# Experts on two token halves, each on its own half of TensorE's rows and columns, with twelve result buffers

**Profile.** The page is one execution under the profiler, slowest core; times in us unless marked ns, Lnnn a source line. Parts: engine busy times, 40 slices in busy tenths (PEclk is TensorE's granted clock), DMA queues, the critical chain, the costliest instruction groups (busy, mean ns, idle before and its releaser), DMA issues.

```text
span 1206.7 us, 17563 instructions
## 1 busy us (share of the span) xinstructions
PE 891.3 (74%) x4403; PEld 565.0 (47%) x4403; DVE 599.9 (50%) x1461; ACT 527.9 (44%) x999; POOL 575.7 (48%) x591
## 2 busy tenths in 40 slices
PE   7877715327558888988889868888788676999934
PEld 4623503124435444544545435445454444777823
DVE  5955704307855454545454534545444334555546
ACT  5544301104335454544444534445444334555547
POOL 3400367571005655555656564656565743444443
PEclk9788956658769998898989988999889978999965
DMA  8700301112233333333333323334333232666548
GB/s 173 127 9 1 109 24 62 41 63 78 102 113 115 102 119 96 113 102 108 105 106 109 111 93 97 114 101 122 92 114 101 76 102 88 217 209 209 186 167 252
DMA packets 74557, 133.60 MB, mean 111 GB/s; under 512 B 16117, under 2 KB 48046, under 8 KB 74512
## 3 DMA queue, kind: packets, MB, share of 16 engines
q1 hardware_dynamic: 54800, 111.29, 29.5%
q0 software_dynamic: 19712, 21.82, 6.6%
HBM read 99.67 MB, written 29.71 MB: 107 GB/s over the span
## 4 chain that ended last, share of the span: by engine, by line
PE 57%; issue 16%; DVE 10%; another core or an unknown queue 7%; ACT 7%; DMA 1%; DVEq 1%; POOL 0%; ACTq 0%; SPq 0%; POOLq 0%
PE bank L1377 27%; PE bank L1391 15%; DVE conv_all L1150 3%; PE bank L1279 3%; PE bank L1356 3%; ACT y_and_rows L752 3%; ACT conv_all L719 2%; PE bank L1403 2%; PE bank L1293 2%; PE bank L1219 2%; PE bank L1298 1%; PE bank L1333 1%; ACT quant_tmp L659 1%; PE bank L1224 1%
## 5 line engine op out<-in xcount | busy, mean ns | idle before, releaser
L557 POOL DMA_INDIRECT result_rows<-conv_all,dest_now x272 | 271.6, 999 | 386.2 <-DVE dest_now L1158 317.7
L1377 PE MATMUL bank<-xT_hi_lo,w 128*128 128x512 f32 (+1 forms) x748 | 309.0, 413 | 105.2 <-DVE conv_all L1150 92.2
L1150 DVE TENSOR_TENSOR conv_all<-conv_all,bank 128x512 f32<-128x512 f32 x340 | 222.9, 684 | 286.8 <-PE bank L1377 122.3
L719 ACT ACTIVATE conv_all<-bank 128x512 f32<-128x512 f32 (+1 forms) x408 | 235.4, 596 | 290.9 <-PE bank L1377 187.2
L549 POOL DMA_INDIRECT expert_rows<-y_and_rows,slot_all x256 | 248.6, 971 | 174.8 <-DVE slot_all L1031 98.0
L1377 PE MATMUL bank<-xT_lo_hi,w 128*128 128x512 f32 (+1 forms) x748 | 288.1, 385 | 0.0
L1377 PEld LDWEIGHTS bank<-xT_hi_lo,w 128*128 128x128 f32 x748 | 144.8, 194 | 210.7 <-DVE conv_all L1150 119.6
L1391 PE MATMUL bank<-conv_all,w 128*64 128x512 f32 (+1 forms) x680 | 209.0, 651 | 22.1 <-issue 8.3
L1377 PEld LDWEIGHTS bank<-xT_lo_hi,w 128*128 128x128 f32 x748 | 145.5, 195 | 20.8
L1391 PEld LDWEIGHTS bank<-conv_all,w 128*64 128x64 f32 x680 | 57.8, 155 | 123.5 <-issue 119.9
L1157 DVE TENSOR_REDUCE conv_all<-bank 128x256 f32<-128x512 f32 x68 | 46.9, 690 | 98.3 <-remote 70.1
(11 more groups left out here) (258 smaller groups left out, 1073.4 us busy)
## 6 DMA issues: line engine op xcount, KB each, us to landing
w<-expert_w SPq DMA_DIRECT2D x68, 704.0 KB
w<-expert_w SPq DMA_DIRECT2D x68, 192.0 KB
conv_all<-expert_rows SPq DMA_DIRECT2D x56, 132.0 KB
expert_w<-w_stacked SPq DMA_DIRECT2D x8, 704.0 KB
result_rows<-conv_all,dest_now POOLq DMA_INDIRECT x272
w_split<-expert_w SPq DMA_DIRECT2D x6, 704.0 KB
w_stacked<-expert_w SPq DMA_DIRECT2D x6, 704.0 KB
x_all<-in_x SPq DMA_DIRECT2D x16, 256.0 KB, 4.2
```

Of the source, the lines that this page charges most:

```text
L557: nc.gpsimd.indirect_dma_start(yout, bass.IndirectOffsetOnAxis(ap=destc[v][:, g:g + 1], axis=0), yrow[v][:, g, :], None, bounds_check=2 * ...
L719: nc.scalar.activation(sbuf[k % 3][0:m, :], h1_ps[k % 3][0:m, :], ACT.Silu).then_inc(silu_rdy, 1)
L1150: V.tensor_tensor(hbuf[k][0:m, :], sbuf[k % 3][0:m, :], h3, ALU.mult).then_inc(mul_rdy, 1)
L1377: ins = mm(ps[k % 3][:, rows_], wbuf[i][u][:, 128 * c:128 * c + 128], xT[p][u][:, rows_], start=p == 0, stop=p == 1)
```

**Old kernel.**

| | before |
|---|---|
| median of 3 runs | 1207.51 us (1195.08 to 1208.4) |
| profiled execution, its time | 1208.56 us |
| its span | 1206.7 us |
| mean granted clock of TensorE | 0.848 |
| PE / DVE / ACT / POOL busy | 74% / 50% / 44% / 48% |
| chain that ended last: PE / issue / DVE / ACT | 57% / 16% / 10% / 7% |

**Task.**

```python
x = x + conv_block(channel_norm(x))
t = tokens(x)                                   # [16384, 64]
n = layernorm(t)
probs = softmax(n @ router_w.T)                 # 8 experts
g, e = top_k(probs, 2); g = g / (g.sum() + 1e-9)
h = silu(n @ w1[e].T) * (n @ w3[e].T)           # hidden 682
y = h @ w2[e].T
out = t + sum_over_2(g * y)
```

**Modification.** The hidden products are no longer made of high and low parts in float32r. A tile is two halves of 256 tokens: the channels of half A lie on partitions 0 to 63, those of half B on 64 to 127, and each half is multiplied in float32 with weights that stand on the same partitions. One transpose turns 128 rows of A together with 128 of B, so a tile has two transposes each way and not four. The down products put half A on columns 0 to 63 and half B on 64 to 127. The high and low split of the weights and of the rows is gone; the padding rows are stored by SyncE and not scattered by GpSimd; the ring of result buffers has twelve and not four; 110 rows and then 4 (not 100 and 3.2) are scattered ahead of each tile's results; and the rows of a tile are asked for right ahead of its weights.

```diff
-    ROWS_AHEAD, ROWS_PER_TILE = 100, 3.2
+    ROWS_AHEAD, ROWS_PER_TILE = 110, 4.0
+    RING = 12
@@ SyncE, the tiles
-                if j + 2 in FULL:
-                    scattered(SNAPS[FULL.index(j + 2) + 1])
-                load_rows(j + 2, j % 2)
+                if j in FULL:
+                    scattered(SNAPS[FULL.index(j) + 1])
+                load_rows(j, j % 2)
+                load_weights(j, j % 2)
+                if j - 2 < E:
+                    pad(j - 2)
@@ GpSimd
             def scatter_y(j, v):
                 wait_apart(pool, yr_sb, j + 3)
+                if j >= 4:
+                    wait_apart(pool, y_out[v], 64 * (j // 4))
@@ ScalarE
             def silu(j, k):
-                act.wait_ge(h1_rdy, KT * j + k + 1)
-                nc.scalar.activation(sbuf[k % 3][0:m, :], h1_ps[k % 3][0:m, :], ACT.Silu)
+                act.wait_ge(ha_rdy, KT * j + k + 1)
+                act.wait_ge(hb_rdy, KT * j + k + 1)
+                nc.scalar.activation(sbuf[k % 3][0:m, :].rearrange("p (i n) -> p i n", i=2),
+                                     h_ps[k % 3][0:m, :, 0:TH], ACT.Silu)
             def copy_xT(j, u):
-                nc.scalar.activation(xT[0][u][:], turn_ps[:], ACT.Copy)
-                nc.scalar.activation(xT[1][u][0:C, :], turn_ps[C:2 * C, :], ACT.Copy)
-                nc.scalar.activation(xT[1][u][C:2 * C, :], turn_ps[0:C, :], ACT.Copy)
+                nc.scalar.activation(xT[u][:], turn_ps, ACT.Copy)
@@ VectorE
-                c(V.tensor_copy(hl[u][:, :, 0, :].bitcast(F32R), xr))
-                V.tensor_tensor(hl[u][:, :, 1, :], xr, hl[u][:, :, 0, :], ALU.subtract)
+                V.tensor_copy(xpair[u], xrow[u][:, :, 0:C].rearrange("p (h q) c -> p q h c", h=2))
             def rows_out
-                V.tensor_reduce(yrow[v], turn_ps[:].rearrange("p (g h c) -> p g c h", g=4, h=2), AX.X, ALU.add)
-                V.tensor_copy(destc[v][:], dest_all[:, bass.ds(j, 1), :].rearrange("p a g -> p (a g)"))
+                V.tensor_copy(yrow[r].rearrange("p (h q) c -> p q h c", h=2),
+                              out_ps.rearrange("p (q h c) -> p q h c", q=2, h=2))
@@ TensorE, up
-                for ps, c, rdy in parts:
-                    for i in range(1 + two):
-                        rows_ = slice(TH * i, TH * i + (T >> two))
-                        for p in range(2):
-                            ins = mm(ps[k % 3][:, rows_], wbuf[i][u][:, 128 * c:128 * c + 128], xT[p][u][:, rows_],
-                                     start=p == 0, stop=p == 1)
+                w, xa, xb_ = wbuf[u], xT[u][0:C, :], xT[u][C:2 * C, :]
+                for i, b in enumerate((b1, b3)):
+                    a_ = mm(h_ps[k % 3][:, 0, TH * i:TH * i + TH], w[0:C, b], xa, start=True, stop=True)
+                    b_ = mm(h_ps[k % 3][:, 1, TH * i:TH * i + TH], w[C:2 * C, b], xb_, start=True, stop=True)
+                a_.then_inc(ha_rdy, 1)
+                b_.then_inc(hb_rdy, 1)
@@ down
-                for e in range(1 + two):
-                    rows_ = slice(TH * e, TH * e + (T >> two))
-                    for i in range(k, k + 2):
-                        h = 64 * (i % 2)
-                        ins = mm(y_ps[h:h + 64, rows_], w2buf[e][u][:, i, :], hbuf[i][:, rows_],
-                                 start=i < 2 and e == 0, stop=i >= KT - 2 and e == two)
+                for i in range(k, k + 2):
+                    for h in range(2):
+                        ins = mm(y_ps[C * h:C * h + C, :], w2buf[h * two][u][:, i, :],
+                                 hbuf[i][:, TH * h:TH * h + TH], start=i == 0, stop=i == KT - 1)
@@ rows_out
-                for g in range(4):
-                    ins = nc.tensor.transpose(turn_ps[:, 128 * g:128 * g + 128], ysb[u][:, 128 * g:128 * g + 128],
+                for q in range(2):
+                    ins = nc.tensor.transpose(out_ps[:, 128 * q:128 * q + 128], ysb[u][:, 128 * q:128 * q + 128],
                                               ident[:])
```

More of the change, by code:

```diff
@@ L58, in conv_moe_kernel @@
     KT = HT + 1
-    WST = (2 * HT + 1) * 128
+    TAIL = HT * 128
+    WST = 2 * TAIL + 128
+    TAIL3 = 64
     LV = len(SNAPS)
-    TAIL3 = 64
     assert NS == 16 and C == 64 and E == 8 and KT == 6 and HR <= 64 and NT % 4 == 0
@@ L76, in sem @@
             return ctx.enter_context(nc.semaphore(name))
-        bank = [ctx.enter_context(nc.psum_tensor(f"bank{i}", [128, 512], F32)) for i in range(8)]
+        banks = [ctx.enter_context(nc.psum_tensor(f"banks{i}", [128, 2, 512], F32)) for i in range(4)]
+        bank = [banks[i // 2][:, i % 2, :] for i in range(8)]
         ident = sb("ident", [128, 128])
@@ L155, in conv_moe_kernel @@
         tmap = sb("tile_map", [1, 4, 128], I32)
[L156 to L161, removed]
+        ends = sb("region_ends", [1, E], I32)
+        wr = sb("w13_rows", [128, HT, 2, C])
+        wt = sb("w13_tail", [HR, 2, C])
         wr2 = sb("w2_rows", [C, HID])
-        wsp = sb("w13_split", [128, 2 * HT + 1, 2, C], F32R)
-        wstk = sb("w13_stacked", [128, WST], F32R)
+        wstk = sb("w13_stacked", [128, TAIL + 128])
         w2s = sb("w2_stacked", [128, KT, C])
-        wbuf = [[sb(f"w13_{u}", [128, WST], F32R)[:, :] for u in range(2)]]
+        wbuf = [sb(f"w13_{u}", [128, WST]) for u in range(2)]
         w2buf = [[sb(f"w2_{u}", [128, KT, C])[:, :, :] for u in range(2)]]
-        wbuf.append([wsp[:, :, :, :].rearrange("p t d c -> p (t d c)"), wstk[:, :]])
         w2buf.append([yb[:, u * KT * C:(u + 1) * KT * C].rearrange("p (k c) -> p k c", k=KT) for u in range(2)])
@@ L190, in conv_moe_kernel @@
         xrow = [carve(4, ROW) for u in range(2)]
-        hl = [carve(4, 2, C) for u in range(2)]
+        xpair = [carve(2, 2, C) for u in range(2)]
         sbuf = [carve(T) for u in range(3)]
@@ L445, in load_weights @@
                     if not first and i == 0:
-                        sp.wait_ge(h1_rdy, KT * j - KT)
-                    sp.dma_start(wbuf[i][u].bitcast(F32), wsc[bass.ds(exp, 128), :]).then_inc(wt_in[i][u], 16)
+                        sp.wait_ge(ha_rdy, KT * j - KT)
+                        sp.wait_ge(hb_rdy, KT * j - KT)
+                    if two:
+                        sp.dma_start(wbuf[u][C * i:C * i + C, :], wsc[bass.ds(exp + C * i, C), :]).then_inc(wt_in[i][u], 16)
+                    else:
+                        sp.dma_start(wbuf[u][:], wsc[bass.ds(exp, 128), :]).then_inc(wt_in[0][u], 16)
                     if not first and i == 0:
@@ L451, in load_weights, with pad @@
                                  ).then_inc(wt_in[i][u], 16)
+            def pad(e):
+                end = sp.value_load(ends[0:1, e:e + 1], min_val=0, max_val=DUMMY - TH)
+                sp.dma_start(xs[bass.ds(end, TH), :].rearrange("(p g) c -> p g c", g=2), pad_rows[:]).then_inc(pad_out, 16)
             scattered(SNAPS[0])
@@ L456, in _ @@
                 load_weights(u, u, first=True)
-            for u in range(2):
-                load_rows(2 + u, u)
-            for j in range(2, NF - 2):
+            for j in range(2, NF):
+                if j in FULL:
+                    scattered(SNAPS[FULL.index(j) + 1])
+                load_rows(j, j % 2)
                 load_weights(j, j % 2)
-                if j + 2 in FULL:
-                    scattered(SNAPS[FULL.index(j + 2) + 1])
-                load_rows(j + 2, j % 2)
+                if j == 2:
+                    sp.wait_ge(ends_rdy, 1)
+                if j - 2 < E:
+                    pad(j - 2)
             sp.wait_ge(tmap_rdy, 2)
[L465 to L469, removed]
+            sp.wait_ge(pad_out, 16 * E)
+            with sp.Fori(NF // 2, NT // 2) as pair_:
                 j = 2 * pair_
                 for u in range(2):
+                    load_rows(j + u, u, two=1)
                     load_weights(j + u, u, two=1)
-                    load_rows(j + u + 2, u, two=1)
-            for u in range(2):
-                load_weights(NT - 2 + u, u, two=1)
             for v in range(4):
@@ L576, in _ @@
                     done += 1
[L577 to L580, removed]
                 scatter_y(j, j % 4)
-            assert done == 2 * GH * NS and padded == NPAD
-            for j in range(NF - 2, NT):
-                scatter_y(j, j % 4)
+            assert done == 2 * GH * NS
             pool.wait_ge(gate_rdy, 1)
@@ L690, in route @@
                 if not first:
[L691 to L698, removed]
+                    wait_apart(act, w_out, 112 * p)
+                act.wait_ge(wt_ps, 3 * p + 1)
+                nc.scalar.activation(wstk[:, 0:512], w_bank(0)[:], ACT.Copy).then_inc(wt_sb, 1)
+                act.wait_ge(wt_ps, 3 * p + 2)
+                nc.scalar.activation(wstk[:, 512:TAIL], w_bank(1)[:, 0:128], ACT.Copy)
+                nc.scalar.activation(wstk[0:C, TAIL:TAIL + 128].rearrange("p (k n) -> p k n", k=2)[:, :, 0:HR],
+                                     w_bank(1)[0:C, 128:128 + 2 * TAIL3].rearrange("p (k n) -> p k n", k=2)[:, :, 0:HR],
```

(86 more changed lines are left out.)

144 lines of the change are left out of this document (61 added, 83 removed).

**Estimate beforehand.** TensorE's chain through 68 expert tiles, with pauses, was the bound. Full tiles of 9.9 us and halved ones of some 8.7 save about 110 us, lighter routing about 10: 1085 us, 1000 to 1190 in 8 of 10 cases.

**Effect.** Slower: a run takes 4.0% more time than it did.

| | before | after |
|---|---|---|
| median | 1201.59 us (1195.08 to 1220.86, 10 runs) | 1250.98 us (1244.59 to 1255.57, 10 runs) |
| ratio after / before, 95% interval | | 1.0405 (1.0373 to 1.0437) |
| profiled execution, its time / span | 1208.56 / 1206.7 us | 1245.86 / 1243.8 us |
| mean granted clock of TensorE | 0.848 | 0.831 |
| first to last copy of a result tile (ScalarE) | 359.4 to 1153.1 us | 362.9 to 1190.4 us |

The kernel became 4% slower. Of the 37 us between the two profiled spans, 34 lie between the first and the last result tile (827.5 us against 793.7). Before the change the expert tiles last to 1153.1 us, then, and not to about 1105. The page after: the engines' slices, the clock, the shares of the chain that ended last, and three of the costliest groups (a group's columns: busy, mean ns of one, idle time before them and its releaser).

What follows compares the result with a forecast made beforehand.

Steps and rivals of the forecast that it cites:

- A clean tile takes 8.5 us: TensorE's expert tile without pauses: 9.0 us before, 8.5 expected, the gain being the halved turns, 0.4 us.
- the up step keeps its time: TensorE's up products: four half-length pass pairs a step, 0.91 us against 0.97, if row halves run side by side.
- About half of the pauses stay: TensorE's pauses between expert tiles: about half expected to stay, giving 9.9 us for each of 56 full tiles.
- The pauses of 2.84 us: Pause in TensorE's tile before the change, ending neither on a matmul nor on a copy.
- The expert stage was to save 110 us: Expert tiles: 9.9 us for 56 full and some 8.7 for 12 halved ones, saving about 110 us.
- The 11.85 us a tile: Spacing of expert tiles before the change, against 9.0 us for a tile that runs clean.
- Twelve result buffers let GpSimd fall behind: Result ring: lets GpSimd's scatters lag; they go every 1.30 us with a 3.11 us wait before a group.
- Eight scatters a tile are 10.4 us until the rows are out, then 5.2: GpSimd's scatters in the tile loop: eight a tile 10.4 us until the rows are out, four 5.2 afterwards.
- The routing stage gains 10 us: Routing stage, ahead of the expert tiles: being lighter, it adds about 10 us to the saving.
- The strongest way to the other side: Row halves run one after the other: up step 1.8 us, tile some 4 us longer, about 1330 us; slower overall 0.15.

**Why the prediction was wrong.**

The prediction said 1085 us, faster; the changed kernel took 1250.98 us against 1201.59, 1.0405 of it (1.0373 to 1.0437).

**The main cause.** In the changed kernel TensorE's completion signals reach the other engines late while GpSimd scatters rows with indirect DMAs, and the tile loop becomes serial with GpSimd's batch. One tile read from the trace: the down products ended at 654.57 us, the copy that waits for them began at 659.51, right after the batch's last scatter; the signal itself is recorded at 659.41. Then copy, turn back, silu, product and VectorE's copy run, and the next result scatter goes at 664.32. Eight scatters of 1.29 us and about 4.7 us of way back are 15.0 us a tile, and 14.93 was measured. (With four scatters the same sum gives 9.86 and 9.28 was measured; there the chain that ends last is TensorE's own work, with one silu and one product between its steps.) Issuing every result scatter twice bore this out: the same sum gave about 1610 us and it took 1621.13, with tiles of 20.34 us. Taking the indirect result scatters away (one plain store for the tile, rows not placed) let TensorE run without a pause once the rows were out, 8.63 us a tile, and the kernel took 1028.46 us.

**Why the same scatters cost less before.** There the down products' signal came on time (0.09 us after their modelled end), and the late one was the turn back's, directly ahead of VectorE's copy and the next scatter: that copy began 2.24 us after the turn back's modelled end (both means over tiles 10 to 30). One tile of the kernel before (timeline, 647 to 654 us):

```profile
648.02 0.60 PE L1403 MATMUL bank<-ident,conv_all 128*128 128x128 f32 x4
...
651.65 0.69 DVE L1157 TENSOR_REDUCE conv_all<-bank 128x256 f32<-128x512 f32 x1 [0.95 <-remote]
```

The turn back ended at 648.62, its signal is recorded at 651.54, and the next result scatter went at 653.29. GpSimd idled about 3.0 us before a batch. After the change the down signal is the late one; copy, turn back, silu and product lie behind it, and GpSimd idles 4.9 us. With the old pacing put back in the changed kernel, so that both kernels scatter the same number a tile, the first 49 tile steps took 13.79 us each against 12.04 before: 85 us more. Three later steps, in which the kernel before waited for its padding scatters, gave 28 back (30.4 us against 58.3). With the change as it was made, the first 37 steps took 549.5 us against 447.6, and the last 30 took 278.0 against 346.1, because the rows were out sooner and nothing waited for padding: 102 us lost, 68 won back, 34 more in all.

That the loop was serial with the batch is shown by the doubling and by the plain store. What in the new stage makes the down products' signal the late one, and which part of the chip holds it (GpSimd's work on the scatters, the writes, or the signals), no run here shows. Scatters are needed for it but aren't enough: with plain result stores in both kernels and rows still scattered, the down products' signal was 0.07 us late in the old stage and 1.4 in the new one.

The trace of the kernel before points to the reason. Its full tiles hold 42 matmul records and its last twelve, the halved ones, 76, as each product of 512 columns is made in two of 256; the new tile holds 72. With four result scatters a tile, the last three full tiles of the kernel before had their down signal 0.05, 0.05 and 0.45 us late, and the next nine, halved ones, 2.06 to 2.24, like the new tiles (2.01 on average). So the late down signal goes with tiles cut into many short matmuls, and the change made every tile one of these. That it is their number is not shown: no run changed it alone.

**The steps of the prediction.**
- *A clean tile takes 8.5 us, 0.4 less than before, and the up step keeps its time as the row halves run side by side.* Right, where nothing is scattered. With plain result stores the new tile is 8.63 us and the old one, treated alike, 8.96. Two products on the two row halves start within 0.01 us of each other, and a pass pair of 256 columns takes 0.21 us at the full clock, 0.86 for an up step where 0.91 was reckoned. The Trainium skill, "TensorE: Matmul & The Clock Gate", in "Why this matters for your kernels", says that small-K matmuls on different row groups run concurrently; the trace agrees, with those 0.01 us.
- *About half of the pauses stay, 9.9 us a full tile.* This step failed. The pauses of 2.84 us became 6.9 to 8.1 us and the full tile 14.93 us while rows were scattered. The expert stage was to save 110 us and took 34 more (827.5 us against 793.7), which is 144 of the 166 us between 1085 and 1251. The 11.85 us a tile that the sum started from were one tile; the first 49 took 12.04 each and three later ones 58.3 together. The prediction took the pause for a wait that more buffers relieve, though the row itself said that the pause ended neither on a matmul nor on a copy, so its sender was unknown. A pause with an unknown cause was given a share to stay.
- *Twelve result buffers let GpSimd fall behind.* They didn't. A ring helps where two engines overlap; here GpSimd idled 4.9 us before each group of scatters, with nothing in the ring to scatter.
- *Eight scatters a tile are 10.4 us until the rows are out, then 5.2.* The figures are right (1.29 us each). But 10.4 us was taken as GpSimd's load beside TensorE, and it was one term of a sum in which the other is the way back.
- *The routing stage gains 10 us.* It didn't: the first result came at 362.9 us, before the change at 359.4, which is some 13 us of the miss. The routing's small matmuls idled 93.0 us in total against 59.6. With all rows scattered ahead of the first result they idled 2.5 to 2.6 us before each where it was read, and that kernel took 1196.71 us, the time of before.
- *The strongest way to the other side was row halves that run one after the other, 1330 us.* Slower it was, but not by that: they ran side by side.

**The other suspects.** With the turn back ahead of the up steps the signal was still 3.18 us late and the kernel took 1337.08 us, so the denser up steps aren't what delays it. With the old pacing it took 1254.4 us, so neither are the four rows a tile. The slower clock goes with the pauses: in the tile told of above TensorE had little to do between 657.4 and 662.5 us, the granted clock was 1.2 GHz from 660.78 to 667.61, and a pass pair took 0.42 us where 0.21 is its time at 2.4. With plain result stores the clock was full throughout the expert stage (357 to 982 us). In that tile the half clock cost nothing: it was low from 647.12 to 650.54, and TensorE had still ended its products 4.9 us before the copy.

**What the rest of the change is worth.** With the result scatters replaced by a plain store in both kernels, the old one took 1011.35 us and the new 1028.46, one run each. New tiles were 9.72 us while rows were scattered, four a tile, and 8.63 later; old ones 8.95 while 3.2 rows a tile were scattered. The 0.3 us a tile is real, and it is lost as soon as scatters run: in the new kernel the down products' signal is then 1.4 us late, and its chain has silu and product (0.6 + 0.7 us) in between up steps; in the old one it was 0.07 us late.

**What to carry to other kernels.**

When the chain of waits of a kernel on one core shows "another core or an unknown queue" again and again, find out what runs beside it before giving the pause a price; here doubling the suspect showed it in one run. Two engines whose work seems to overlap may be taking turns: set the idle time before each batch beside the pace. Where batch plus way back is the pace, more buffers have nothing to hold, as the twelve here had not; what shortened the tile here was fewer operations in a batch (9.28 us with four scatters, 14.93 with eight). The way back is counted from the signal that comes late, so a change that moves the lateness one step up the chain can cost more than its own saving.

**What the runs showed of the hardware that was not expected.**

- An indirect DMA of GpSimd of 128 rows takes 0.97 to 0.99 us and goes every 1.27 to 1.30. While such DMAs went one after another beside the new stage, the down products' signals came late after their modelled end: on average 5.00 us with eight a tile, 5.94 with twelve, 2.01 with four result scatters, 1.4 with four row scatters, 0.06 with none. Matmuls of the routing with nothing in the records to wait for idled 2.5 to 2.6 us before each. Not all signals are held: before the change the down products' came within 0.09 us, and with a plain result store the old stage's came within 0.07 beside 3.2 row scatters a tile. In the old kernel's halved tiles, with 76 matmul records and not 42, four scatters were enough for 2.1 to 2.2 us.
- The Trainium skill, "Perfetto Trace Analysis", in "Tensor Engine Instruction (MATMUL, LD_WEIGHTS)", says that a matmul's recorded end is estimated and that its semaphore is pushed only once PSUM has acknowledged the writes. The trace agrees that the end isn't the signal: on undisturbed stretches the signal came 0.01 to 0.03 us after it, and beside scatters up to 6 us. The late signals of three up steps came 0.12 us apart, where a step takes 0.86, so it wasn't those products that were still running. Whether the write or the signal was held isn't shown.
- With four scatters a tile and the way back at the full clock the new stage still isn't TensorE alone: from 1052.35 us the chain of the changed kernel goes through silu and product once in every tile.

```profile
1051.93 0.41 PE banks L1354
1052.35 0.61 ACT conv_all L713
...
1052.98 0.70 DVE conv_all L1118
```
